# Moving the per-unit transposes of a DLRM interaction kernel from TensorE to a transposing DMA

## The chip, the cores and the metric

The kernel runs on one core of a Trainium2 chip. The metric is the device time of one execution in microseconds (us). TensorE multiplies and transposes, VectorE and ScalarE do element-wise work, GpSimd issues the indirect gathers, and SyncE issues the other transfers; each of the five runs its own instructions in order, and they meet at semaphores.

## The reference, cut to what matters

```python
e = stack([tbl_0[ids[:, 0]], ..., tbl_25[ids[:, 25]]], axis=1)      # 2048 x 26 x 128, fp32
all_emb = concatenate([bottom_output[:, None, :], e], axis=1)       # 2048 x 27 x 128
gram = einsum('bfd,bgd->bfg', all_emb, all_emb)
z = gram[:, triu_i, triu_j]                                         # 351 pairs above the diagonal
h = concatenate([z, bottom_output], axis=1)                         # 2048 x 479
h = maximum(h @ W_top1 + b_top1, 0)                                 # 512
h = maximum(h @ W_top2 + b_top2, 0)                                 # 256
y = h @ W_top3                                                      # 2048 x 1
```

The tables have 1,000 to 125,000 rows of 128 floats.

## The kernel before, in words

The 2,048 samples are 16 tiles of 128, and a tile has four blocks of 32 samples. The steps `b` = 0 to 63 go over the blocks. Two tiles are a group (`n` = 0 to 7).

Every sample needs its 27 feature vectors with the 128 features on the partitions: the tile `XT` holds them, [feature, tile slot, sample, 27 slots]. They come there in three ways.

- *Gathered units.* A unit is 512 rows: one block's 32 samples times 16 tables, or, where a group looks up only 6 tables, one further unit a tile of 128 samples times 4 tables (`j is None`). GpSimd gathers a unit with four indirect transfers of 128 rows (L318) into a slot of `X`, a ring of 7 slots. TensorE transposes it with four transposes (`transposes`, L329) into the one PSUM tile `xt_ps`. ScalarE copies it from there to `XT` (`move_xt`, L471 and L475) and frees `xt_ps`. `xt_full` and `xt_moved` count these steps.
- *Lookups of small tables.* The ten smallest tables lie in SBUF, split into two parts (`tab`), in 8 or 10 chunks of 128 rows. VectorE compares the ids with row numbers and writes one-hot matrices (L496); TensorE multiplies table chunk by one-hot, two products a chunk (L366), into one of two PSUM banks `hot_ps`; ScalarE copies the result to `XT` (`place_hot`, L604). A lookup covers a group (256 samples) and one table. A lookup may start when the one two places before it has been copied away. `HOTS` says how many tables a group looks up: 6 in groups 0 and 4, 10 in the others.
- *The bottom vector* is loaded transposed and copied by ScalarE (`place_bottom`, L613).

TensorE's step `b`: transposes of the units of block b+1 around a first run of lookups, grams of 16 samples (L346), a second run of lookups, grams of 16 samples, then its share of the layers for earlier tiles (L385, L404, L407, L419). The lookups of group n are spread over the eight steps of group n-1; those of group 0 stand before step 0, and the last eight steps have none. The gram of block b waits for the move of its unit (`xt_moved`), and the first gram of a tile for the lookups and the bottom vector.

ScalarE's step `b`: `relus`, moves of the units of block b+1, copies of the lookups that end in step b, at times a bottom copy, and in steps 0 to 3 the splitting of late table pieces. Its order is written out by hand, as are the others'.

SyncE loads table pieces, ids (`load_low_ids`, `load_high_ids`, as soon as the one-hots before them are made), bottom vectors and weights.

Of the kernel before, what the change touches and what calls it, by code (L numbers as in the profile page):

```python
# [27 lines left out]
ROWS = 128  # L28
RING = 7
XTILES = 4  # L30
# [9 lines left out]
GROUPS = TILES // 2  # L40
HOTS = [HOT_BASE, HOT, HOT, HOT, HOT_BASE, HOT, HOT, HOT]
FIRST = [sum(HOTS[:n]) for n in range(GROUPS + 1)]
# [52 lines left out]
def build(nc, table, rows_in, hot_ids, hot_tables, bottom_t, w1, b1, w2, row_vecs, out):  # L95
# [14 lines left out]
    with ExitStack() as ctx:  # L110
# [11 lines left out]
        idx = rows_sb[:, 0:TILES * TILE_COLUMNS]  # L122
        X = sb("X", [P, RING, BLOCKS, D])
        XT = sb("XT", [P, XTILES, P, SLOTS])
        ids_wide = sb("ids_wide", [ROWS, HOT, WIDE], i16)
# [51 lines left out]
        bottom_placed = sem("bottom_placed")  # L177
        xt_full = sem("xt_full")
        xt_moved = sem("xt_moved")
# [56 lines left out]
        def _(sp):  # L236
            LOW = HOT // 2

            def load_low_ids(n):

                if n > 0:
                    sp.wait_ge(onehot_ready, ASKED_AT[FIRST[n - 1] + LOW, 0])
                sp.dma_start(ids_wide[:, 0:LOW, :], hot_ids[n:n + 1, 0:LOW, :].to_broadcast([ROWS, LOW, WIDE])
                             ).then_inc(ids_low_in, 16)
# [34 lines left out]
            load_bottom(0)  # L279
            load_low_ids(1)  # L280
            for q in range(FIRST_PIECE[HOT_BASE], FIRST_PIECE[HOT_BASE + 1]):
                load_piece(q)
            load_high_ids(1)
            for q in range(FIRST_PIECE[HOT_BASE + 1], FIRST_PIECE[HOT]):
                load_piece(q)
            load_bottom(1)
# [3 lines left out]
            sp.dma_start(vec_sb[:], row_vecs.to_broadcast([P, 2, N2])).then_inc(vecs_in, 16)  # L290
            for n in range(2, GROUPS):
                load_low_ids(n)
                load_high_ids(n)
                if n >= BOTTOMS // 2:
                    load_bottom(n)
            sp.wait_ge(prod_done, TILES)
# [4 lines left out]
        def _(pool):  # L301
# [12 lines left out]
            for n, (t, j) in enumerate(UNITS):  # L314
                wait(pool, xt_full, n - RING + 1)
                for k in range(FOUR):
                    column = TILE_COLUMNS * t + (k if j is None else BLOCKS + FOUR * j + k)
                    pool.indirect_dma_start(X[:, n % RING, k, :], None, table,  # L318
                                            bass.IndirectOffsetOnAxis(idx[:, column:column + 1], 0)
                                            ).then_inc(gathered[n % RING], 16)  # L320

        @block.tensor
        def _(pe):
            def transposes(n):

                pe.wait_ge(gathered[n % RING], 16 * FOUR * (n // RING + 1))
                wait(pe, xt_moved, n)
                for k in range(FOUR):
                    mm = pe.transpose(xt_ps[:, P * k:P * (k + 1)], X[:, n % RING, k, :], ident[:])  # L329
                mm.then_inc(xt_full, 1)  # L330

            def gram(b, run):
# [106 lines left out]
            def step(b):  # L439
                for n in UNITS_OF.get(b + 1, [])[:-1]:  # L440
                    transposes(n)
                lookup_run(b, 0)
                for n in UNITS_OF.get(b + 1, [])[-1:]:
                    transposes(n)
                gram(b, 0)
                for run in range(1, RUNS):
                    lookup_run(b, run)
                    gram(b, run)
                mlp(b // BLOCKS, b % BLOCKS)
# [3 lines left out]
            for u in range(HOT_BASE):  # L453
                lookups(0, PRODUCTS[0][u], PRODUCTS[0][u + 1])
                if u >= 3 and u - 3 in UNITS_OF[0]:
                    transposes(u - 3)
            for b in range(TILES * BLOCKS):
# [7 lines left out]
        def move_xt(eng, copy, n):  # L465

            t, j = UNITS[n]
            eng.wait_ge(xt_full, n + 1)
            if j is None:
                wait(eng, gram_full, BLOCKS * (t - XTILES + 1))  # L470
                copy(XT[:, t % XTILES, :, ALWAYS:ALWAYS + SOMETIMES],  # L471
                     xt_ps[:].rearrange("d (s f) -> d s f", f=FOUR)).then_inc(xt_moved, 1)
            else:
                wait(eng, gram_full, BLOCKS * (t - XTILES) + j + 1)
                copy(XT[:, t % XTILES, PAD * j:PAD * (j + 1), 0:ALWAYS].rearrange("d s (k f) -> d s k f", f=FOUR),  # L475
                     xt_ps[:].rearrange("d (k s f) -> d s k f", s=PAD, f=FOUR)).then_inc(xt_moved, 1)

# [115 lines left out]
        def _(act):  # L593
            def moves(b):
                for n in UNITS_OF.get(b, []):
                    move_xt(act, nc.scalar.copy, n)

            def place_hot(i):

# [45 lines left out]
            def step(b):  # L645
# [5 lines left out]
                if j == 2:  # L651
                    place_bottom(t + 1)
                if b < SOMETIMES:
                    u = HOT_BASE + b
# [6 lines left out]
            for u in range(HOT_BASE):  # L661
                for q in range(FIRST_PIECE[u], FIRST_PIECE[u + 1]):
                    split_first(q)
                if u > 0:
                    place_hot(u - 1)
                if u >= 4 and u - 4 in UNITS_OF[0]:
                    move_xt(act, nc.scalar.copy, u - 4)
            place_hot(HOT_BASE - 1)
            act.wait_ge(b1_in, 16)
            place_bottom(0)  # L670
# [60 lines left out]
```

## Time and profile before

| | us |
|---|---|
| runs: median, lowest, highest | 382.87, 382.22, 383.4 |
| profiled execution, its own time | 383.92 |
| its span in the trace | 382.0 |
| mean granted TensorE clock | 0.982 of full speed |

The page gives busy times of each engine, the chain of work that ended last, followed back from the last instruction, and the costliest groups of instructions with their idle time and what ended it. "Issue to landing" of a transfer counts from its issue on the queue to its last byte. PEld is TensorE's weight load, which overlaps PE. Times of the timeline are starts, counted from the start of the span.

### The profile page before, as it was taken

How to read it: one execution, taken by the hardware profiler on the slowest of the kernel's cores; microseconds unless marked ns; L12 is line 12 of the kernel's file. 1: busy time of each engine (PE TensorE's matmuls, PEld its weight loads, DVE VectorE, ACT ScalarE, POOL GpSimd, SP SyncE). 2: the span in 40 equal slices, each digit the busy share in tenths (PEclk: the TensorE clock that was granted, in tenths of full speed). 3: DMA queues.
4: the chain of work that ended last, by engine and by line, in shares of the span. 5: the costliest groups of instructions: out<-in, count | busy, mean ns of one | idle time of the engine just before them, and what ended most of it. 6: DMA issues, size and time to landing. Idle time of an engine off the chain costs nothing.

```text
span 382.0 us, 14045 instructions
## 1 busy us (share of the span) xinstructions
PE 352.3 (92%) x6112; PEld 314.9 (82%) x6112; DVE 260.0 (68%) x781; ACT 118.2 (31%) x218; POOL 263.6 (69%) x281
## 2 busy tenths in 40 slices
PE   0979789999998999989998999989999899999997
PEld 1867779889887998968887998969999799897886
DVE  4999999976675867656547866659675786623232
ACT  3354642333231331313332331323223233132311
POOL 6777777777777777777777777777777777773000
PEclk9999989999998999989999999989999999999999
DMA  6766674331232322221332322322223212121000
GB/s 230 198 150 200 180 257 133 93 92 50 56 100 55 87 57 54 74 57 51 95 98 54 88 57 52 103 57 85 57 55 102 56 50 58 49 57 39 4 2 1
DMA packets 16684, 32.42 MB, mean 85 GB/s; under 512 B 5488, under 2 KB 8176, under 8 KB 16496
## 3 DMA queue, kind: packets, MB, share of 16 engines
q0 software_dynamic: 8704, 17.84, 18.6%
q1 hardware_dynamic: 7920, 13.69, 11.2%
q8 instruction: 48, 0.79, 0.9%
q14 instruction: 12, 0.10, 0.1%
HBM read 31.50 MB, written 0.01 MB: 82 GB/s over the span
## 4 chain that ended last, share of the span: by engine, by line
PE 79%; DVE 17%; DMA 2%; issue 1%; ACT 0%; SPq 0%; ACTq 0%; DVEq 0%
PE hot_ps L366 36%; DVE onehot L496 12%; PE h_ps L407 10%; PE gram_ps L346 10%; PE h_ps L419 9%; PE xt_ps L329 7%; PE h_ps L404 5%; DVE tab L545 3%; PE zt_ps L385 2%; DMA stage_sb<-in_hot_dram 2%; DVE h L535 1%; DVE Z L504 1%; PE hot_ps L407 0%; DMA ids_wide<-in_hot_ids_dram 0%; PE xt_ps L407 0%
## 5 line engine op out<-in xcount | busy, mean ns | idle before, releaser
L318 POOL DMA_INDIRECT X<-in_table_dram,rows_sb x272 | 262.3, 964 | 84.3 <-issue 81.4
L496 DVE TENSOR_SCALAR onehot<-ids_wide,row_value 128x256 fp32r<-128x256 int16 x640 | 197.9, 376 | 84.1 <-PE hot_ps L366 82.8
L366 PE MATMUL hot_ps<-onehot,tab 128*128 128x256 f32 x1280 | 194.3, 300 | 12.6 <-DVE onehot L496 12.3
L366 PEld LDWEIGHTS hot_ps<-onehot,tab 128*128 128x128 f32 x1280 | 169.0, 196 | 19.5 <-issue 12.5
L475 ACT COPY XT<-xt_ps 128x512 f32<-128x512 f32 x64 | 39.0, 609 | 168.5 <-PE xt_ps L329 168.5
L346 PEld LDWEIGHTS gram_ps<-XT 128*27 128x27 f32 x4096 | 40.6, 105 | 21.2 <-issue 12.4
L604 ACT COPY XT<-hot_ps 128x256 f32<-128x256 f32 x72 | 49.6, 689 | 24.9 <-PE hot_ps L366 24.9
L346 PE MATMUL gram_ps<-XT 128*27 128x26 f32 x4096 | 53.5, 190 | 2.5 <-DVE Z L504 1.7
L407 PE MATMUL h_ps<-stage_sb,w_sb 128*128 128x256 f32 (+3 forms) x198 | 45.1, 363 | 0.0
L419 PE MATMUL h_ps<-w_sb,stage_sb 128*128 128x256 f32 x128 | 34.8, 419 | 9.3 <-DVE h L535 9.3
L329 PE MATMUL xt_ps<-ident,X 128*128 128x128 f32 x272 | 41.0, 273 | 2.5 <-ACT XT L471 2.2
L407 PEld LDWEIGHTS h_ps<-stage_sb,w_sb 128*128 128x128 f32 (+1 forms) x198 | 35.7, 191 | 4.3
L419 PEld LDWEIGHTS h_ps<-w_sb,stage_sb 128*128 128x128 f32 x128 | 24.7, 203 | 13.4 <-DVE h L535 10.1
L329 PEld LDWEIGHTS xt_ps<-ident,X 128*128 128x128 f32 x272 | 31.7, 141 | 3.8 <-issue 3.1
L625 ACT ACTIVATE stage_sb<-h_ps,b_sb 128x256 f32<-128x256 f32 (+1 forms) x33 | 13.4, 455 | 49.7 <-PE h_ps L407 46.1
L504 DVE STREAM_TRANSPOSE Z<-gram_ps 128x832 f32<-128x832 f32 x16 | 16.7, 1043 | 7.7 <-PE gram_ps L346 7.7
L404 PE MATMUL h_ps<-bottomT,w_sb 128*128 128x256 f32 (+1 forms) x66 | 21.0, 400 | 0.1
L535 DVE TENSOR_TENSOR h<-h_ps,vec_sb 128x256 f32<-128x256 f32 x16 | 6.7, 416 | 15.8 <-PE h_ps L419 15.8
L633 ACT CAST tab<-stage_sb 128x512 fp32r<-128x512 f32 (+1 forms) x25 | 13.7, 591 | 9.7 <-DMA stage_sb<-in_hot_dram 9.6
L545 DVE TENSOR_TENSOR tab<-stage_sb,tab 128x512 fp32r<-128x512 f32 (+1 forms) x25 | 15.3, 638 | 0.9 <-ACT tab L633 0.9
L526 DVE COPY stage_sb<-zt_ps 128x384 f32<-128x384 f32 x16 | 8.8, 548 | 7.0 <-PE zt_ps L385 6.9
L404 PEld LDWEIGHTS h_ps<-bottomT,w_sb 128*128 128x128 f32 x66 | 9.9, 188 | 1.1 <-ACT stage_sb L625 0.2
(32 smaller groups left out, 59.6 us busy)
## 6 DMA issues: line engine op xcount, KB each, us to landing
ids_wide<-in_hot_ids_dram SPq DMA_DIRECT2D x14, 320.0 KB, 3.7
X<-in_table_dram,rows_sb POOLq DMA_INDIRECT x272
stage_sb<-in_hot_dram SPq DMA_DIRECT2D x15, 256.0 KB, 4.6
stage_sb<-in_hot_dram SPq DMA_DIRECT2D x10, 192.0 KB, 3.2
bottomT<-in_bottom_t_dram SPq DMA_DIRECT2D x8, 128.0 KB, 4.1
w_sb<-in_w_dram SPq DMA_DIRECT2D x1, 1024.0 KB, 7.9
w_sb<-in_w_dram SPq DMA_DIRECT2D x1, 512.0 KB
vec_sb<-in_vecs_dram SPq DMA_DIRECT2D x1, 256.0 KB
```

The costliest lines, as they stand in the source:

```text
L318: pool.indirect_dma_start(X[:, n % RING, k, :], None, table, bass.IndirectOffsetOnAxis(idx[:, column:column + 1], 0)).then_inc(gathered[n ...
L329: mm = pe.transpose(xt_ps[:, P * k:P * (k + 1)], X[:, n % RING, k, :], ident[:])
L346: mm = pe.matmul(gram_ps[PAD * q:PAD * q + SLOTS, group // GROUPS_PER_BANK, at:at + NG], sample, sample[:, 1:SLOTS], start=True, stop=True)
L366: mm = pe.matmul(hot_ps[i % 2][:, 0:WIDE], tab[u][:, part, D * c:D * (c + 1)], onehot[p % ONEHOTS][:, c - PIECE[u][h], :], start=(c == 0 a ...
L404: pe.matmul(h1_bank(g, c), w1_sb[:, len(CHUNKS), P * c:P * (c + 1)], bottomT[:, bottom:bottom + count, :], start=True, stop=False)
L407: mm = pe.matmul(h1_bank(g, c), w1_sb[0:k, j, P * c:P * (c + 1)], ZT[g % 2][0:k, j, 0:count, :], start=False, stop=(j == len(CHUNKS) - 1))
L419: mm = pe.matmul(h2_ps[:, 0:N2], h1T[:, c, P * (t % 2):P * (t % 2 + 1)], w2_sb[:, c, :], start=(c == 0), stop=(c == C1 - 1))
L475: copy(XT[:, t % XTILES, PAD * j:PAD * (j + 1), 0:ALWAYS].rearrange("d s (k f) -> d s k f", f=FOUR), xt_ps[:].rearrange("d (k s f) -> d s ...
L496: compared = dve.tensor_scalar(onehot[p % ONEHOTS][:, c - PIECE[u][h], :], ids_wide[:, u, :], row_value[:, c:c + 1], None, ALU.is_equal)
L504: dve.transpose(Z[:].rearrange("p g (b m) -> p g b m", b=2), gram_ps[:, :, 0:NG * GROUPS_PER_BANK].rearrange("p b (m g) -> p g b m", g=NG) ...
L545: dve.tensor_tensor(tab[u][:, 1, at], stage[q % STAGES][:, 0:at.stop - at.start], tab[u][:, 0, at], ALU.subtract).then_inc(part1, 1)
L604: act.copy(XT[:, at:at + 2, :, hot_slot(u)], hot_ps[i % 2][:, 0:WIDE].rearrange("d (t s) -> d t s", t=2)).then_inc(hot_placed, 1)
```

## The change

The units are no longer transposed by TensorE. ScalarE copies a gathered unit, read as 16-bit words, into `planes`, in which each table's rows have their 128 low words and then their 128 high words (`split_words`). SyncE issues one transposing DMA a unit from `planes` to `turned` (`turn`), both with two slots, and ScalarE's `move_xt` interleaves the words in `XT` again with two copies, one for each half. The ring `X` goes from 7 to 3 slots, and a slot is freed by the split. Group 4 looks up ten tables instead of six, so tiles 8 and 9 lose their extra unit: 66 units instead of 68, 76 lookups instead of 72.

```diff
-RING = 7
+RING = 3
+TURNED = 2
+EARLY = 4
...
-HOTS = [HOT_BASE, HOT, HOT, HOT, HOT_BASE, HOT, HOT, HOT]
+HOTS = [HOT_BASE] + [HOT] * (GROUPS - 1)
...
+        planes = sb("planes", [P, TURNED, BLOCKS, 2, D], i16)
+        turned = sb("turned", [P, TURNED, 2 * BLOCKS, P], i16)
...
         @block.sync
...
+            def turn(n):
+
+                sp.wait_ge(planes_ready, n + 1)
+                wait(sp, xt_moved, n - TURNED + 1)
+                sp.dma_start_transpose(turned[:, n % TURNED, :, :], planes[:, n % TURNED, :, :, :].rearrange("p k h d -> p (k h d)")
+                                       ).then_inc(turned_in[n % TURNED], 16)
...
             load_low_ids(1)
+            turn(0)
+            turn(1)
+            load_high_ids(1)
             for q in range(FIRST_PIECE[HOT_BASE], FIRST_PIECE[HOT_BASE + 1]):
                 load_piece(q)
-            load_high_ids(1)
-            for q in range(FIRST_PIECE[HOT_BASE + 1], FIRST_PIECE[HOT]):
-                load_piece(q)
+            for b in range(1, EARLY):
+                for n in UNITS_OF[b]:
+                    turn(n)
+                for q in range(FIRST_PIECE[HOT_BASE + b], FIRST_PIECE[HOT_BASE + b + 1]):
+                    load_piece(q)
...
-            for n in range(2, GROUPS):
-                load_low_ids(n)
-                load_high_ids(n)
-                if n >= BOTTOMS // 2:
-                    load_bottom(n)
+            for b in range(EARLY, TILES * BLOCKS):
+                for n in UNITS_OF[b]:
+                    turn(n)
+                n = b // (2 * BLOCKS)
+                if b % (2 * BLOCKS) == 0 and 2 <= n + 1 < GROUPS:
+                    load_low_ids(n + 1)
+                if b % (2 * BLOCKS) == 2 and 2 <= n + 1 < GROUPS:
+                    load_high_ids(n + 1)
+                if b % (2 * BLOCKS) == 3 and BOTTOMS // 2 <= n + 1 < GROUPS:
+                    load_bottom(n + 1)
...
         @block.gpsimd
...
-                wait(pool, xt_full, n - RING + 1)
+                wait(pool, planes_ready, n - RING + 1)
...
         @block.tensor
...
-            def transposes(n):
-
-                pe.wait_ge(gathered[n % RING], 16 * FOUR * (n // RING + 1))
-                wait(pe, xt_moved, n)
-                for k in range(FOUR):
-                    mm = pe.transpose(xt_ps[:, P * k:P * (k + 1)], X[:, n % RING, k, :], ident[:])
-                mm.then_inc(xt_full, 1)
...
             def step(b):
-                for n in UNITS_OF.get(b + 1, [])[:-1]:
-                    transposes(n)
                 lookup_run(b, 0)
-                for n in UNITS_OF.get(b + 1, [])[-1:]:
-                    transposes(n)
                 gram(b, 0)
...
         def move_xt(eng, copy, n):
 
             t, j = UNITS[n]
-            eng.wait_ge(xt_full, n + 1)
+            words = XT[:].bitcast(i16).rearrange("d t s (f h) -> d t s f h", h=2)
+            eng.wait_ge(turned_in[n % TURNED], 16 * (n // TURNED + 1))
...
             else:
                 wait(eng, gram_full, BLOCKS * (t - XTILES) + j + 1)
-                copy(XT[:, t % XTILES, PAD * j:PAD * (j + 1), 0:ALWAYS].rearrange("d s (k f) -> d s k f", f=FOUR),
-                     xt_ps[:].rearrange("d (k s f) -> d s k f", s=PAD, f=FOUR)).then_inc(xt_moved, 1)
+                for h in range(2):
+                    moved = copy(words[:, t % XTILES, PAD * j:PAD * (j + 1), 0:ALWAYS, h].rearrange("d s (k f) -> d s k f", f=FOUR),
+                                 turned[:, n % TURNED, h::2, :].rearrange("d k (s f) -> d s k f", f=FOUR))
+            moved.then_inc(xt_moved, 1)
...
         @block.scalar
...
+            def split_words(b):
+                for n in UNITS_OF.get(b, []):
+                    act.wait_ge(gathered[n % RING], 16 * FOUR * (n // RING + 1))
+                    if n >= TURNED:
+                        act.wait_ge(turned_in[n % TURNED], 16 * (n // TURNED))
+                    act.copy(planes[:, n % TURNED, :, :, :],
+                             X[:, n % RING, :, :].bitcast(i16).rearrange("p k (d h) -> p k h d", h=2)
+                             ).then_inc(planes_ready, 1)
...
                 if j == 2:
                     place_bottom(t + 1)
+                split_words(b + 2)
                 if b < SOMETIMES:
...
-                if u >= 4 and u - 4 in UNITS_OF[0]:
-                    move_xt(act, nc.scalar.copy, u - 4)
+                if u == HOT_BASE - 2:
+                    split_words(0)
             place_hot(HOT_BASE - 1)
+            moves(0)
+            split_words(1)
```

## Rows read from the trace of the kernel before

**Rows 1.** The page: span, then busy time, share and instructions of each engine.
```profile
span 382.0 us, 14045 instructions
PE 352.3 (92%) x6112; PEld 314.9 (82%) x6112; DVE 260.0 (68%) x781; ACT 118.2 (31%) x218; POOL 263.6 (69%) x281
```

**Rows 2.** The page: the chain that ended last, by engine and by line.
```profile
PE 79%; DVE 17%; DMA 2%; issue 1%; ACT 0%; SPq 0%; ACTq 0%; DVEq 0%
PE hot_ps L366 36%; DVE onehot L496 12%; PE h_ps L407 10%; PE gram_ps L346 10%; PE h_ps L419 9%; PE xt_ps L329 7%; PE h_ps L404 5%; DVE tab L545 3%; PE zt_ps L385 2%; DMA stage_sb<-in_hot_dram 2%; DVE h L535 1%; DVE Z L504 1%; PE hot_ps L407 0%; DMA ids_wide<-in_hot_ids_dram 0%; PE xt_ps L407 0%
by line: PE hot_ps L366 35.8%; DVE onehot L496 11.9%; PE h_ps L407 10.4%; PE gram_ps L346 10.3%; PE h_ps L419 8.9%; PE xt_ps L329 6.9%; PE h_ps L404 4.7%; DVE tab L545 3.4%; PE zt_ps L385 1.9%; DMA stage_sb<-in_hot_dram 1.5%; issue 0.8%; DV
```

**Rows 3.** Groups by line and form: count, busy us, mean ns of one, idle before.
```profile
L496 DVE TENSOR_SCALAR onehot<-ids_wide,row_value 128x256 fp32r<-128x256 int16 x640 | 197.9, 376 | 84.1 <-PE hot_ps L366 82.8 <-DMA ids_wide<-in_hot_ids_dram 0.5
L604 ACT COPY XT<-hot_ps 128x256 f32<-128x256 f32 x72 | 49.6, 689 | 24.9 <-PE hot_ps L366 24.9
L475 ACT COPY XT<-xt_ps 128x512 f32<-128x512 f32 x64 | 39.0, 609 | 168.5 <-PE xt_ps L329 168.5
L625 ACT ACTIVATE stage_sb<-h_ps,b_sb 128x256 f32<-128x256 f32 x28 | 11.8, 471 | 39.5 <-PE h_ps L407 39.5
L625 ACT ACTIVATE stage_sb<-h_ps,b_sb 128x128 f32<-128x128 f32 x5 | 1.6, 364 | 10.2 <-PE h_ps L407 6.6 <-PE h_ps L419 3.5
```

**Rows 4.** Who waited for whom: us in total, times, longest us.
```profile
ACT XT L475 <- PE xt_ps L329: 168.5, 60, 7.0
```

**Rows 5.** TensorE's timeline in group 4: start us, us, then the work.
```profile
206.77 0.60 PE L329 MATMUL xt_ps<-ident,X 128*128 128x128 f32 x4
207.30 0.42 PE L346 MATMUL gram_ps<-XT 128*27 128x26 f32 x32
207.65 1.58 PE L366 MATMUL hot_ps<-onehot,tab 128*128 128x256 f32 x11
```

**Rows 6.** The chain in order of time: start us, us, what.
```profile
205.62 1.31 PE hot_ps L366 x11
...
209.58 1.50 PE hot_ps L366 x11
...
300.86 1.31 PE hot_ps L366 x11
```

**Rows 7.** ScalarE's timeline in group 4.
```profile
216.11 0.61 ACT L475 COPY XT<-xt_ps 128x512 f32<-128x512 f32 x1 [3.35 <-PE xt_ps L329]
216.61 0.69 ACT L604 COPY XT<-hot_ps 128x256 f32<-128x256 f32 x1
217.61 0.69 ACT L604 COPY XT<-hot_ps 128x256 f32<-128x256 f32 x1 [0.31 <-PE hot_ps L366]
218.05 0.50 ACT L613 COPY XT<-bottomT 128x128 f32<-128x128 f32 x1
```

**Rows 8.** Transfers of the whole span: count, KB each, median us to landing.
```profile
stage_sb<-in_hot_dram SPq DMA_DIRECT2D x15, 256.0 KB, 4.6
...
rows_sb<-in_rows_dram SPq DMA_DIRECT2D x1, 170.0 KB, 2.3
...
out_dram<-y SPq DMA_DIRECT2D x1, 8.0 KB, 1.4
```

**Rows 9.** Transfers from 72 to 344 us, the same columns.
```profile
ids_wide<-in_hot_ids_dram SPq DMA_DIRECT2D x9, 320.0 KB, 3.6
bottomT<-in_bottom_t_dram SPq DMA_DIRECT2D x5, 128.0 KB, 3.6
```

**Rows 10.** The start: lookup copies on ScalarE and the first gram on TensorE.
```profile
22.65 0.67 ACT L604 COPY XT<-hot_ps 128x256 f32<-128x256 f32 x1 [1.97 <-PE hot_ps L366]
30.54 0.67 ACT L604 COPY XT<-hot_ps 128x256 f32<-128x256 f32 x1 [3.19 <-PE hot_ps L366]
32.99 0.42 PE L346 MATMUL gram_ps<-XT 128*27 128x26 f32 x32
```

**Rows 11.** TensorE's timeline at the end: grams of the last steps.
```profile
345.91 0.73 PE L346 MATMUL gram_ps<-XT 128*27 128x26 f32 x64
347.33 0.98 PE L346 MATMUL gram_ps<-XT 128*27 128x26 f32 x64
...
362.45 0.74 PE L346 MATMUL gram_ps<-XT 128*27 128x26 f32 x64
366.82 0.74 PE L346 MATMUL gram_ps<-XT 128*27 128x26 f32 x64
```

**Rows 12.** All gathers: duration ns min, median, max, then first and last start us.
```profile
L318 POOL DMA_INDIRECT X<-in_table_dram,rows_sb x272: 940/944/1320, 3.9 to 347.8; - x136
```

**Rows 13.** Stretches: length, busy us of each engine, granted clock, DMA share, GB/s.
```profile
20.00:30.00 10.00, 7.83 (x58) 6.71 (x57) 9.94 (x30) 4.32 (x9) 7.87 (x8) 1.00 0.67 181
...
40.00:54.00 14.00, 11.82 (x199) 10.80 (x198) 14.00 (x41) 7.17 (x14) 10.65 (x12) 0.88 0.69 197
```

More of the change, by code:

```diff
@@ L177, in build @@
         bottom_placed = sem("bottom_placed")
-        xt_full = sem("xt_full")
+        planes_ready = sem("planes_ready")
+        turned_in = [sem(f"turned_in{s}") for s in range(TURNED)]
         xt_moved = sem("xt_moved")
@@ L454, in _ @@
                 lookups(0, PRODUCTS[0][u], PRODUCTS[0][u + 1])
-                if u >= 3 and u - 3 in UNITS_OF[0]:
-                    transposes(u - 3)
             for b in range(TILES * BLOCKS):
@@ L467, in move_xt @@
             t, j = UNITS[n]
-            eng.wait_ge(xt_full, n + 1)
+            words = XT[:].bitcast(i16).rearrange("d t s (f h) -> d t s f h", h=2)
+            eng.wait_ge(turned_in[n % TURNED], 16 * (n // TURNED + 1))
             if j is None:
                 wait(eng, gram_full, BLOCKS * (t - XTILES + 1))
-                copy(XT[:, t % XTILES, :, ALWAYS:ALWAYS + SOMETIMES],
-                     xt_ps[:].rearrange("d (s f) -> d s f", f=FOUR)).then_inc(xt_moved, 1)
+                for h in range(2):
+                    moved = copy(words[:, t % XTILES, :, ALWAYS:ALWAYS + SOMETIMES, h].rearrange("d (k s) f -> d k s f", k=FOUR),
+                                 turned[:, n % TURNED, h::2, :].rearrange("d k (s f) -> d k s f", f=FOUR))
             else:
                 wait(eng, gram_full, BLOCKS * (t - XTILES) + j + 1)
-                copy(XT[:, t % XTILES, PAD * j:PAD * (j + 1), 0:ALWAYS].rearrange("d s (k f) -> d s k f", f=FOUR),
-                     xt_ps[:].rearrange("d (k s f) -> d s k f", s=PAD, f=FOUR)).then_inc(xt_moved, 1)
+                for h in range(2):
+                    moved = copy(words[:, t % XTILES, PAD * j:PAD * (j + 1), 0:ALWAYS, h].rearrange("d s (k f) -> d s k f", f=FOUR),
+                                 turned[:, n % TURNED, h::2, :].rearrange("d k (s f) -> d s k f", f=FOUR))
+            moved.then_inc(xt_moved, 1)
         @block.vector
```

## The prediction, made before the change was run

> **What bounds the kernel now.** I read the page's busy shares and the chain of waits first [rows 1, 2]. TensorE is busy for 92% of the span and carries 79% of the chain; its lookups alone are 36% of it. VectorE's one-hots are 12%, and ScalarE carries 0%. Next the costliest groups [rows 3] and the waits [rows 4]: ScalarE spends 168.5 us idle in front of its unit copies, waiting for TensorE's transposes. It looks like room for new work, and the question is whether that room can be used in the order in which ScalarE runs. The timeline of TensorE [rows 5] gives the beat: two runs of lookups, two of grams, the transposes of the next unit. From one group's first lookups to those of the group after next, 205.62 to 300.86 us [rows 6], 16 steps take 95.2 us, 5.95 us a step.
>
> **What TensorE gains and pays.** Four transposes hold it from 206.77 to 207.30 us, 0.53 us a unit [rows 5]; the chain puts 6.9% of the span, 26.4 us, on them [rows 2]. All go. Added are four lookups in group 4, tables of 10 chunks, two products a chunk: 80 matmuls. Eleven take 1.50 us on the chain [rows 6], 0.136 us each, so 10.9 us. TensorE's balance is 26.4 - 10.9 = 15.5 us to the good, and its step falls from 5.95 to about 5.4 us. Group 4 is no longer short. VectorE makes 40 more one-hots at 376 ns, beside TensorE's work. SyncE's and GpSimd's queues are below.
>
> **What ScalarE gets.** Before: one copy a unit, 609 ns. After: a split of 1,024 words, then two moves of 512 words. A 16-bit copy is not in the trace. Relu takes 364 ns for 128 and 471 ns for 256 elements [rows 3], 0.84 ns an element, so 1,024 cost 364 + 896 x 0.84 = 1.1 us. A move has the element count of today's unit copy, also written in runs of four: 609 ns, and the next copy starts 0.50 us after it [rows 7]. I take 1.1 for the split and 1.0 for two moves. Nothing excludes a price for lone 16-bit words in each 4-byte cell. The nearest rows are copies that scatter lone elements: the lookups' copy takes 689 ns where Relu takes 471 for as many [rows 3], 218/256 = 0.85 ns an element. Charged on all 2,048 words that is 1.7 us a unit, the upper end; no price at all is the lower, and I take it because today's unit copy scatters runs of four without one.
>
> **The wait that the change makes.** In step b ScalarE now does: moves of unit b+1, copies of the lookups that ended, split of unit b+2; and step b+1 begins with the moves of unit b+2 (after at most two Relus). Only the split releases `turn` on SyncE, and only the landing of that transfer releases the moves. ScalarE runs in order, so it stands still for the whole flight. Behind the moves are queued the copies of the next lookups, which TensorE waits for two lookups later, and the next split. `turned` has two slots, but with this order one unit at a time is in flight. So per step:
>
> moves 1.0 + 1.25 lookup copies at 0.45 (217.61 to 218.05 us, [rows 7]; 70 copies over 56 steps) = 0.56 + a quarter of a bottom copy 0.13 + split 1.1 + handovers, estimated 0.1 = 2.9 us, plus the flight L.
>
> The Relus and, in steps 0 to 3, the table splits lie inside the flight and cost nothing.
>
> **The flight.** No transfer of SBUF to SBUF or through the transposing path is in the trace. One unit is 128 x 1,024 x 2 bytes = 256 KB. Bounds: 8 KB takes 1.4 us from issue to landing and 170 KB in an empty machine 2.3; 256 KB in the crowded start takes 4.6 [rows 8]. In the steady stretch, with the gathers' traffic beside it, 320 KB takes 3.6 us and 128 KB takes 3.6 too [rows 9]: same queue, same stretch, and size hardly matters. I take 3.6 for L.
>
> In the Trainium skill, "DMA: Bandwidth & Descriptors", section "Latency and other measured facts", an effective 261 GB/s is measured for DMA transposes. By that the bytes would take 1.0 us, L would be some 2.4 us over the 8 KB row, and the time would be 383 us. "VectorE: DVE Perf Modes", section "The three transpose paths", speaks against the change: 1,309 ns for a 128 x 128 block by DMA against 390 on TensorE. Eight blocks in turn would be 10.5 us, and the time 892 us. No row of before decides between these two.
>
> **The sum.** Step: 2.9 + 3.6 = 6.5 us, against TensorE's 5.4: ScalarE and the transfer set the pace. Start: the two splits of block 0 follow the lookup copy of 22.65 us [rows 10] and end at 25.3; both transfers land before the copy of 30.54 us. Then come four moves (2.0 us), the split of unit 2 and the bottom copy: `turn(2)` is issued at 34.1, against a first gram at 32.99 us before [rows 10], and the moves of block 1 start at 34.1 + L = 37.7. From there 55 steps of 6.5 give 395.2; tile 1 has one extra unit (split, two moves, a second transfer behind the first): 2.6, so 397.8 for block 56. In the last eight steps there are no lookups. Before, they ran at TensorE's pace, 1.4 to 4.4 us from gram to gram [rows 11]; now the loop still holds each for 6.5 - 0.56 = 5.9: seven more are 41.6, to 439.4. Then the moves (1.1) and the old ending, from the last gram at 366.82 to 382.0 us [rows 11], 15.2: 455.7. The profiled execution took 383.92 us for a span of 382.0, 1.9 more: 457.6. It lies 1.05 above the median, so I forecast **457 us**, a fifth slower. As a formula: 51 + L + 62 x (2.9 + L + a), a being the extra price of 16-bit words.
>
> **The other queues.** GpSimd's 272 gathers start from 3.9 to 347.8 us, 1.27 us apart [rows 12], 5.1 a unit. The ring of 3 ties gather n to split n-3; at 6.5 us a step it keeps up. On SyncE, `turn(2)` stands ahead of the pieces of hot table 7: issued from 34.5 us, the last lands 1.3 + 4.6 later, at 40.4, when ScalarE asks for them behind its split in step 1 (37.7 + 2.8), so that they cost nothing while the loop binds. The transposes also stand ahead of the ids: the low ids of a group now go out behind the split two steps ahead of their first lookup, instead of half a group ahead, and land 3.6 us later, about when that lookup could start. One-hots then come late by 1 to 2 us a group; TensorE's 1.1 us of slack a step covers that, and without the cover it is at most 7 x 2 = 14 us. The clock was granted at 1.00 (2.4 GHz) in a stretch where TensorE was busy 78% and at 0.88 in one with 84% [rows 13]; at 5.4 of 6.5 us (83%) I charge nothing.
>
> **Rivals.**
> 1. *Short flight, loop and TensorE level.* With L under 2.5 us, steps are TensorE's 5.4: step 55 ends near 334.8 and the split of unit 57 at 334.3. Then seven flights and six loops without lookups remain: 334.3 + 7L + 6 x 2.34 + 18.2 (moves, ending, and the 1.9) = 366.5 + 7L. At L = 2.3 that is 382.6. For it: the 170 KB row. Against: it ran alone, where here the gathers run beside.
> 2. *Faster.* The same with L from 1.4 to 2.2: 376.7 to 382. Place: the last eight steps; it decides at L = 2.25, below which the 15.5 us on TensorE are kept in part. At the low end the gathers bind: four units from 334.3 at 5.08 us, landing 1.4, split, flight, moves and ending give 375.3 + L. Only the 8 KB row speaks for such a flight.
> 3. *Blocks in turn.* If a unit moves as eight blocks one after another, each at least the 1.4 us of the 8 KB row, L is 11.2 and the time 51 + 11.2 + 62 x 14.1 = 936 us. Against: large transfers in the trace show no such sum.
>
> **How the numbers follow.** A single measurement of this kernel tells 0.3% from no change. The likeliest case, the loop with L of 2.5 to 4.6 us and up to 1.7 us more on ScalarE, gets 0.77; the short flight level with TensorE 0.10 (half of it within 0.3%); faster 0.06; blocks in turn, or all prices at their upper end together, 0.07. The likeliest case runs from 51 + 2.6 + 62 x 5.5 = 395 to 51 + 4.6 + 62 x 8.35 = 573 (L of 4.6 and half the word price; or L of 3.6 with all of it, 563). The range takes in most of the short flight: 386 to 575, leaving about one in ten on either side. Faster 0.06, same 0.05, slower 0.89.
>
> **What would show it.** In the profile after: ScalarE's moves waiting for the DMA of `turned` about 62 times, some 3 us each; TensorE's busy share near 75%, its grams waiting for ScalarE; the chain of waits going in turn through DMA and ScalarE with about 6.5 us a step to the last block, and 5.9 in the last eight. Splits of 1.1 and moves of 0.6 us would confirm ScalarE's prices. Wrong would be a flight under 2.5 us, or splits of 2 us and over; if TensorE stays above 90%, the loop does not bind.

## The result, and the profile after

The changed kernel takes 563.13 us (median of 10 runs, 557.42 to 565.72) against 382.93 us before, a ratio of 1.466 [1.461, 1.472]. The direction was as forecast, the size was not: 457 us had been expected, 74 us more; it is 180 us more. Ratios here and below leave out runs over 1.5% above the fastest of their kernel; the fifth and the eighth experiment had such runs, and their traces are of them.

The page of the kernel after, which answers to [rows 1, 2]: span, busy times, and the chain by engine and by line.

```profile
span 560.2 us, 13960 instructions
PE 384.8 (69%) x5920; PEld 336.1 (60%) x5920; DVE 265.4 (47%) x821; ACT 233.7 (42%) x352; POOL 270.1 (48%) x273
DMA 42%; ACT 22%; PE 16%; DVE 10%; issue 7%; SPq 2%; ACTq 0%; DVEq 0%
DMA turned<-planes 36%; ACT planes L615 9%; DVE onehot L508 8%; ACT XT L486 7%; PE hot_ps L380 6%; DMA ids_wide<-in_hot_ids_dram 5%; PE h_ps L433 5%; ACT XT L625 4%; PE h_ps L421 3%; SPq L248 1%; DVE tab L557 1%; PE gram_ps L360 1%; PE h_ps L418 1%; DMA stage_sb<-in_hot_dram 1%; ACT XT L481 1%
```

TensorE has left the chain (79% before, 16% now) although no engine is full: DMA and ScalarE hold 64% of it while ScalarE is busy for 42% of the span. A chain through two units that are both half idle is a chain of handovers.

The groups on ScalarE, which answer to [rows 3], and the waits, which answer to [rows 4].

```profile
L486 ACT COPY XT<-turned 128x512 int16<-128x512 int16 x128 | 100.6, 863 | 238.0 <-DMA turned<-planes 238.0
L615 ACT COPY planes<-X 128x1024 int16<-128x1024 int16 x66 | 70.3, 1069 | 0.0
L625 ACT COPY XT<-hot_ps 128x256 f32<-128x256 f32 x76 | 48.6, 680 | 43.4 <-PE hot_ps L380 43.4
```
```profile
ACT XT L486 <- DMA turned<-planes: 238.0, 62, 6.2
...
DVE onehot L508 <- DMA ids_wide<-in_hot_ids_dram: 70.2, 12, 11.7
...
PE h_ps L433 <- DVE h L547: 46.9, 6, 9.6
```

The first wait is the forecast one, 62 times, 3.8 us each. The second and third were 0.5 and 9.3 us in all before.

An ordinary step, from ScalarE's and SyncE's timeline (start us, us, work, in brackets the idle time before it).

```profile
319.20 1.55 ACT L486 COPY XT<-turned 128x512 int16<-128x512 int16 x2 [4.42 <-DMA turned<-planes]
...
320.60 0.66 ACT L625 COPY XT<-hot_ps 128x256 f32<-128x256 f32 x1
...
321.04 1.07 ACT L615 COPY planes<-X 128x1024 int16<-128x1024 int16 x1
...
322.14 1.62 SPq L248 DMA_TRANSPOSE turned<-planes  x1
...
326.55 1.55 ACT L486 COPY XT<-turned 128x512 int16<-128x512 int16 x2 [4.44 <-DMA turned<-planes]
```

Moves 1.40 (319.20 to 320.60), one lookup copy 0.44, split 1.07, flight (from the end of the split to the start of its moves) 4.44, sum 7.35 us, which is the step. The structure is the predicted one; two of its terms are not.

A long step, in the chain in order of time.

```profile
229.89 1.23 SPq L248
231.18 4.54 DMA ids_wide<-in_hot_ids_dram
235.74 2.26 DVE onehot L508 x9
238.11 2.97 DVE onehot L508 x11
241.47 3.78 PE h_ps L433 x8
245.25 1.76 PE hot_ps L380 x11
248.64 1.11 ACT planes L615
249.76 4.84 DMA turned<-planes
```

The ids go out behind a transfer on SyncE's queue (the first row), 4.5 us later VectorE makes 20 one-hots in a row, and only then the layer-3 work that stands behind them. TensorE's layer 2 waits for that, the lookups stand behind layer 2, ScalarE's lookup copy waits for them, and the next split stands behind the copy. From one unit's moves to the next it is 12.5 to 14.1 us here instead of 7.4, once in each of the groups 2 to 6.

The start, on SyncE's queue and on ScalarE.

```profile
56.06 8.32 SPq L270 DMA_DIRECT2D stage_sb<-in_hot_dram  x3
...
64.43 0.91 SPq L279 DMA_DIRECT2D bottomT<-in_bottom_t_dram  x2
...
65.38 0.57 SPq L305 DMA_DIRECT2D w_sb<-in_w_dram  x1
66.00 0.43 SPq L306 DMA_DIRECT2D w_sb<-in_w_dram  x1
66.47 0.43 SPq L307 DMA_DIRECT2D vec_sb<-in_vecs_dram  x1
...
67.00 8.09 SPq L248 DMA_TRANSPOSE turned<-planes  x2
78.01 2.19 ACT L481 COPY XT<-turned 128x512 int16<-128x512 int16 x2 [13.92 <-DMA turned<-planes]
```

The two units of tile 1's first block were split by 62.7 us. Their transfers stood behind three table pieces and then behind 1.8 MB of weights, and the first landed at 78.

**Where the 104.5 us went** (span 560.2 against a forecast of 455.7), by the starts of the moves, for block 4 those of its second unit, rounded:

| stretch | forecast | measured | over |
|---|---|---|---|
| to the moves of block 1 | 37.7 | 41.3 | 3.6 |
| block 1 to 4, with the extra unit | 22.1 | 38.7 | 16.6 |
| block 4 to 56: 52 steps | 338 (6.5 each) | 416.3 | 78.3 |
| of that, 5 long steps of 13.5 beyond a step of 7.4 | | | 30.5 |
| of that, all 52 steps at 7.42 beyond 6.5 | | | 47.8 |
| block 56 to 63 | 41.6 | 45.5 | 3.9 |
| ending | 16.3 | 18.3 | 2.0 |

### The profile page after: what moved, and what is told of

Its sections match the earlier page's. It is cut to its first block, busy times and chain, and to the rows that moved or that the text cites. A ratio compares the mean times of both kernels' runs of the same rounds, so it can differ in the third digit from the quotient of the medians.

```text
span 560.2 us, 13960 instructions
## 1 busy us (share of the span) xinstructions
PE 384.8 (69%) x5920; PEld 336.1 (60%) x5920; DVE 265.4 (47%) x821; ACT 233.7 (42%) x352; POOL 270.1 (48%) x273
## 2 busy tenths in 40 slices
DMA packets 86125, 49.46 MB, mean 88 GB/s; under 512 B 75056, under 2 KB 77616, under 8 KB 85936
## 4 chain that ended last, share of the span: by engine, by line
DMA 42%; ACT 22%; PE 16%; DVE 10%; issue 7%; SPq 2%; ACTq 0%; DVEq 0%
DMA turned<-planes 36%; ACT planes L615 9%; DVE onehot L508 8%; ACT XT L486 7%; PE hot_ps L380 6%; DMA ids_wide<-in_hot_ids_dram 5%; PE h_ps L433 5%; ACT XT L625 4%; PE h_ps L421 3%; SPq L248 1%; DVE tab L557 1%; PE gram_ps L360 1%; PE h_ps L418 1%; DMA stage_sb<-in_hot_dram 1%; ACT XT L481 1%
## 5 line engine op out<-in xcount | busy, mean ns | idle before, releaser
L340 POOL DMA_INDIRECT X<-in_table_dram,rows_sb x264 | 268.8, 1018 | 254.9 <-ACT planes L615 191.3
L508 DVE TENSOR_SCALAR onehot<-ids_wide,row_value 128x256 fp32r<-128x256 int16 x680 | 202.8, 366 | 197.6 <-PE hot_ps L380 118.4
L380 PE MATMUL hot_ps<-onehot,tab 128*128 128x256 f32 x1360 | 231.4, 322 | 94.5 <-ACT XT L625 81.2
L380 PEld LDWEIGHTS hot_ps<-onehot,tab 128*128 128x128 f32 x1360 | 199.8, 216 | 107.1 <-ACT XT L625 88.8
L486 ACT COPY XT<-turned 128x512 int16<-128x512 int16 x128 | 100.6, 863 | 238.0 <-DMA turned<-planes 238.0
L433 PE MATMUL h_ps<-w_sb,stage_sb 128*128 128x256 f32 x128 | 40.0, 467 | 46.9 <-DVE h L547 46.9
L615 ACT COPY planes<-X 128x1024 int16<-128x1024 int16 x66 | 70.3, 1069 | 0.0
L421 PE MATMUL h_ps<-stage_sb,w_sb 128*128 128x256 f32 (+3 forms) x198 | 56.9, 435 | 0.0
L421 PEld LDWEIGHTS h_ps<-stage_sb,w_sb 128*128 128x128 f32 (+1 forms) x198 | 44.7, 238 | 7.8
L418 PE MATMUL h_ps<-bottomT,w_sb 128*128 128x256 f32 (+1 forms) x66 | 26.2, 486 | 1.7 <-ACT stage_sb L646 1.6
L547 DVE TENSOR_TENSOR h<-h_ps,vec_sb 128x256 f32<-128x256 f32 x16 | 6.7, 419 | 20.4 <-PE h_ps L433 20.4
L481 ACT COPY XT<-turned 128x512 int16<-128x512 int16 x4 | 4.5, 1242 | 13.9 <-DMA turned<-planes 13.9
```

The source lines that it names most:

```text
L340: pool.indirect_dma_start(X[:, n % RING, k, :], None, table, bass.IndirectOffsetOnAxis(idx[:, column:column + 1], 0)).then_inc(gathered[n ...
L380: mm = pe.matmul(hot_ps[i % 2][:, 0:WIDE], tab[u][:, part, D * c:D * (c + 1)], onehot[p % ONEHOTS][:, c - PIECE[u][h], :], start=(c == 0 a ...
L418: pe.matmul(h1_bank(g, c), w1_sb[:, len(CHUNKS), P * c:P * (c + 1)], bottomT[:, bottom:bottom + count, :], start=True, stop=False)
L421: mm = pe.matmul(h1_bank(g, c), w1_sb[0:k, j, P * c:P * (c + 1)], ZT[g % 2][0:k, j, 0:count, :], start=False, stop=(j == len(CHUNKS) - 1))
L433: mm = pe.matmul(h2_ps[:, 0:N2], h1T[:, c, P * (t % 2):P * (t % 2 + 1)], w2_sb[:, c, :], start=(c == 0), stop=(c == C1 - 1))
L486: moved = copy(words[:, t % XTILES, PAD * j:PAD * (j + 1), 0:ALWAYS, h].rearrange("d s (k f) -> d s k f", f=FOUR), turned[:, n % TURNED, h ...
```

## The experiments

They were made four, four and three at a time, each time beside the kernel before (medians of 383.2 to 384.2 us). The third, ninth and tenth are single runs; ten runs of the changed kernel spread from 557.4 to 565.7 us.

**1. The ids sooner.**

```diff
-                if b % (2 * BLOCKS) == 0 and 2 <= n + 1 < GROUPS:
-                    load_low_ids(n + 1)
-                if b % (2 * BLOCKS) == 2 and 2 <= n + 1 < GROUPS:
+                if b % (2 * BLOCKS) == 5 and n + 2 < GROUPS:
+                    load_low_ids(n + 2)
+                if b % (2 * BLOCKS) == 1 and 2 <= n + 1 < GROUPS:
                     load_high_ids(n + 1)
```

> SyncE's queue alone is changed: the low ids of a group go out behind the transfer of a block three steps sooner in the eight, the high ids one step sooner. Theory Q (the long steps, some 13.4 us against 7.4 once in eight steps, come from ids that stand behind the transfers on SyncE's queue; VectorE waits for them in order, with the layer-3 work of an earlier tile behind): the five long steps of about 6 us and one of 2 us vanish, 33 us, and the time is about 530 us. Theory S (the long step belongs to the layers, which TensorE does at that place whatever the ids do): no change, 560 to 565 us.

Measured: 543.2 us, 1.416 [1.410, 1.422]. The wait of the one-hots for ids falls from 70.2 to 1.6 us, and no step after block 4 is longer than 9.6 us.

```profile
DVE onehot L508 <- DMA ids_wide<-in_hot_ids_dram: 1.6, 1, 1.6
```

Theory Q holds; the gain is 20 us and not 33, since the other steps grew from 7.4 to about 7.7 us. ScalarE's waits for transfers are 249.7 us instead of 238.0; why the other steps grew was not separated.

**2. The split ahead of the moves.**

```diff
                 relus(t, j)
+                split_words(b + 2)
                 moves(b + 1)
...
-                split_words(b + 2)
```

> ScalarE's order alone is changed: in step b the split of unit b+2 stands ahead of the moves of unit b+1, so that a transfer flies while ScalarE does the moves and lookup copies. Theory L (a step is the serial sum of moves, lookup copies, split and a flight of 4.4 us in which ScalarE stands still): the step falls from 7.4 us to TensorE's 5.4 to 5.8 us; with the long steps and the slow start left in, 445 to 480 us. Theory D (the transfers themselves are the limit: two in flight slow each other, or a transfer holds the DMA engines some 4 us): the flight grows as the step shrinks, the step stays near 7 us, 540 to 565 us. If the gathers bind, with three slots freed only by the split, the step is 5.1 us or more and GpSimd no longer waits.

Measured: 431.3 us, 1.127 [1.121, 1.134]: 132 us for the place of one line. ScalarE and SyncE in this kernel:

```profile
299.01 1.09 ACT L615 COPY planes<-X 128x1024 int16<-128x1024 int16 x1
...
299.99 1.60 ACT L486 COPY XT<-turned 128x512 int16<-128x512 int16 x2
300.13 1.68 SPq L248 DMA_TRANSPOSE turned<-planes  x1
...
301.44 0.69 ACT L625 COPY XT<-hot_ps 128x256 f32<-128x256 f32 x1
301.89 1.09 ACT L615 COPY planes<-X 128x1024 int16<-128x1024 int16 x1
...
303.01 1.23 SPq L248 DMA_TRANSPOSE turned<-planes  x1
304.48 1.59 ACT L486 COPY XT<-turned 128x512 int16<-128x512 int16 x2 [1.50 <-DMA turned<-planes]
```

The moves at 299.99 wait for nothing, and 1.50 us are left of the next flight. The transfer issued at 300.13 lands at 304.48 and the next is issued at 303.01, so two fly at once; the first takes 4.35 us, no longer than in an ordinary step above. Where ScalarE still waits for one, 28 times, the median flight is 4.98 us, so some take longer here. But the step between two units shrinks to 5.3 us in the median: theory L holds, theory D falls. The gain lies above the range that L gave. Two things beside the loop changed: the wait of TensorE's lookups for their copies falls from 81.2 to 20.0 us, and the granted clock rises from 0.81 to 0.92, with TensorE busy 82% instead of 69% (means of stretches at 1.2 and 2.4 GHz). What each is worth was not separated.

**3. Half the blocks.** The low words are not transferred; both moves read the high words.

```diff
-        planes = sb("planes", [P, TURNED, BLOCKS, 2, D], i16)
+        planes = sb("planes", [P, TURNED, 2, BLOCKS, D], i16)
...
-                sp.dma_start_transpose(turned[:, n % TURNED, :, :], planes[:, n % TURNED, :, :, :]...
+                sp.dma_start_transpose(turned[:, n % TURNED, 0:BLOCKS, :], planes[:, n % TURNED, 1, :, :]...
```

> Leaves out the transposing of the low words: four blocks of 128 x 128 words a unit are transferred instead of eight, and both moves read the high words, so that the low half of each float is a copy of its high half. Theory F (the flight is nearly all fixed latency, as the rows of before suggested for transfers of 128 to 320 KB): flight 4.2 to 4.4 us, time 550 to 563 us. Theory B (the flight grows with the blocks, some 0.3 to 0.4 us a block over a fixed part of 1.4 us): flight 2.8 to 3.2 us, 62 steps shorter by 1.2 to 1.6 us, time 465 to 490 us.

Measured: 518.7 us in one run, between the two ranges. A step of it:

```profile
299.15 1.08 ACT L615 COPY planes<-X 128x1024 int16<-128x1024 int16 x1
...
300.26 2.08 SPq L248 DMA_TRANSPOSE turned<-planes  x1
...
303.73 1.55 ACT L486 COPY XT<-turned 128x512 int16<-128x512 int16 x2 [3.50 <-DMA turned<-planes]
```

The flight, taken from the end of a split to the start of its moves where ScalarE waited, is 3.43 us in the median against 4.26 with eight blocks; its floor, seen many times over, is 2.46 against 3.10. Neither theory holds as put: 0.16 us a block in the floor, over a fixed part of about 1.8.

**4. All three** (ids sooner, split ahead, weights from ScalarE's queue).

```diff
-            sp.dma_start(w1_sb[:], w1).then_inc(w1_in, 16)
-            sp.dma_start(w2_sb[:], w2).then_inc(w2_in, 16)
-            sp.dma_start(vec_sb[:], row_vecs.to_broadcast([P, 2, N2])).then_inc(vecs_in, 16)
...
+                if b == 0:
+                    act.dma_start(w1_sb[:], w1).then_inc(w1_in, 16)
+                if b == 2:
+                    act.dma_start(w2_sb[:], w2).then_inc(w2_in, 16)
+                    act.dma_start(vec_sb[:], row_vecs.to_broadcast([P, 2, N2])).then_inc(vecs_in, 16)
```

> The ids sooner, the split ahead, and the three weight loads (1.8 MB, which stand ahead of the transfers of unit 5 on SyncE's queue) issued from ScalarE's queue in steps 0 and 2. If the excess is the serial loop, the ids and the weights and nothing else: about 550 us less 110 for the loop, 33 for the ids and 12 for the weights, 385 to 415 us, with TensorE busy over 90% in the middle. If the transfers are the limit (theory D): 500 to 520 us. If the gathers bind with three slots: TensorE near 85%, 415 to 440 us.

Measured: 400.6 us, 1.047 [1.042, 1.052], as the first case had it; TensorE is busy for 95% of the stretch from 90 to 340 us. Alone, the ids, the split ahead and the weights (first, second and fifth run) gave back 20, 132 and 12 us, 164 in all; together they give back 162.5.

**5. The weights alone** (the diff of the fourth run on the changed kernel).

> The changed kernel, with the three weight loads alone taken off SyncE's queue and issued from ScalarE's, in steps 0 and 2. Theory W (the step of 21.9 us around the extra unit of tile 1 is long since its two transfers fly behind 1.8 MB of weights): that step falls by 8 to 12 us, time about 552 us. Theory P (it is long since the transfers stand behind table pieces, which wait for VectorE, which waits for ScalarE): it falls by under 4 us, time 558 to 563 us.

Measured: 551.0 us, 1.433 [1.423, 1.443]. The step around the extra unit falls from 21.9 to 13.6 us. Theory W holds for these 8 us; where the other 4 came out was not separated. 13.6 is still far above an ordinary step, and theory P's part is tested by the eighth run. The loads are on another queue here and also earlier, at 32 and 52 us instead of 65; which of the two counts was not separated.

**6. The ten lookups of group 4, in the kernel before** (the line of `HOTS` alone).

> The kernel before, with the ten lookups of group 4 alone. The prediction's price: 80 matmuls at 0.136 us, 10.9 us, less two units' transposes and moves, 1.1 us: 392 to 394 us. Rival: the lookups fill idle time of the short steps, which GpSimd's gathers set: no change, 382 to 385 us.

Measured: 391.6 us, 1.019 [1.012, 1.026], 7.4 us more; the rival falls. The price of 10.9 less 1.1, 9.8 us, lies at the upper end of the interval (4.7 to 10 us).

**7. The same with the ring of 3** (`RING = 3`).

> The same with the ring of 3 slots. If a short ring costs only where steps are shorter than a unit's gathers (5.08 us), that is in the last eight steps: 4 to 12 us above the run with the ring of 7. If three slots already starve the steady stretch: 20 us and more above it. If it costs nothing: within 2 us of it.

Measured: 400.2 us, 1.041 [1.034, 1.049], 8.6 us above the sixth: the first case. From block 56 to block 63 the moves take 27.5 us instead of 20.4 in the sixth run. These two lines of the change thus cost about 16 us before any unit is transposed by DMA.

**8. The fourth run, with the first turns ahead of the table pieces.**

```diff
             for b in range(1, EARLY):
-                for n in UNITS_OF[b]:
+                for n in UNITS_OF[b] * (b == 1) + UNITS_OF[b + 1]:
                     turn(n)
...
             for b in range(EARLY, TILES * BLOCKS):
-                for n in UNITS_OF[b]:
+                for n in UNITS_OF[b] * (b > EARLY):
                     turn(n)
```

> All three edits of the run with 400.6 us, and in the first blocks the transfer of block b+1 stands on SyncE's queue ahead of the table pieces of block b, instead of behind those of block b-1. Theory P (the first four steps take 8 to 10 us each since a transfer stands behind pieces that wait for ScalarE's own later work): block 4 is moved at about 60 us instead of 70.9, time 388 to 392 us, still above the kernel before. Rival (the one-hots and table splits of VectorE set the first steps): within 3 us of 400.6. If the rest is no longer on the path and the whole saving on TensorE comes out: under 383 us.

Measured: a ratio of 1.018 [1.009, 1.027], which is 391 us; all four runs lie between 390.3 and 397.9 us. Block 4 is moved at 63.3 us instead of 70.9. From there to block 56 a step takes 5.45 us, the 5.4 that the prediction gave TensorE. With the same lookups and ring, the transposes on TensorE (seventh run, 398.7 to 401.0 us) take 2.3% longer by this ratio; the slowest run here is 0.8 us below the fastest there.

**9. No gathers after the third unit.** Later units are split from the rows that lie in the slots.

```diff
-            for n, (t, j) in enumerate(UNITS):
+            for n, (t, j) in enumerate(UNITS[:RING]):
...
-                    act.wait_ge(gathered[n % RING], 16 * FOUR * (n // RING + 1))
+                    act.wait_ge(gathered[n % RING], 16 * FOUR)
```

> Leaves out the gathers after the first three units; all later units are split from the rows that lie in the three slots. Everything else is the changed kernel. Theory G (a flight is 3.1 us by itself, and the 1.1 to 1.3 us above that in the median come from gathers that fly at the same time, since the split releases both): the flight is 3.1 us in nearly every step, 62 x 1.2 = 70 us less, about 490 us. Theory I (the flight of some 4.3 us belongs to the transfer and its issue behind ScalarE's split): 4.2 to 4.4 us as before, 550 to 563 us.

Measured: 510.5 us in one run. Its moves as a group:

```profile
L486 ACT COPY XT<-turned 128x512 int16<-128x512 int16 x128 | 101.0, 867 | 177.9 <-DMA turned<-planes 177.9
```

The median flight is 3.11 us, and ScalarE waits 177.9 us for transfers instead of 238.0. Theory G holds: 3.1 us is the transfer's own, the 1.15 us above it come from gathers. In the changed kernel the end of a split lets both start at once, the transfer and the gather that refills the slot. The time fell by 53 us and not by 70. In the trace of the changed kernel, 14 of the 62 flights that its moves waited for take 3.1 to 3.2 us, and at most two gathers start in each of them; the other 48 take 4.0 us and more, and three or four start in each. Forty-eight times 1.15 us is 55 us, about what came out. One of the 14, where GpSimd starts a single gather:

```profile
366.52 1.07 ACT L615 COPY planes<-X 128x1024 int16<-128x1024 int16 x1
...
367.87 3.27 POOL L340 DMA_INDIRECT X<-in_table_dram,rows_sb  x1 [3.71 <-ACT planes L615]
370.69 1.56 ACT L486 COPY XT<-turned 128x512 int16<-128x512 int16 x2 [3.10 <-DMA turned<-planes]
...
371.44 0.94 POOL L340 DMA_INDIRECT X<-in_table_dram,rows_sb  x1 [0.31 <-issue]
```

**10. Moves that write neighbouring words.** Both halves of each float are high words.

```diff
-                    moved = copy(words[:, t % XTILES, PAD * j:PAD * (j + 1), 0:ALWAYS, h].rearrange("d s (k f) -> d s k f", f=FOUR),
-                                 turned[:, n % TURNED, h::2, :]...
+                    moved = copy(XT[:].bitcast(i16)[:, t % XTILES, PAD * j:PAD * (j + 1), 0:2 * ALWAYS].rearrange("d s (k e) -> d s k e", e=2 * FOUR)[:, :, :, FOUR * h:FOUR * (h + 1)],
+                                 turned[:, n % TURNED, 1::2, :]...
```

> The moves write the high words alone, in runs of four neighbouring words instead of one word in each 4-byte cell, so that both halves of each float are high words of two tables' rows. Element counts and reads are the same. Theory C (the price of a move, 0.86 us against 0.61 for the same count of floats, comes from lone 16-bit words in 4-byte cells): 0.60 to 0.65 us each, 62 x 0.5 = 31 us less, 525 to 540 us. Theory R (it comes from 16-bit operands or from reading SBUF and not PSUM): 0.86 us as before, 555 to 565 us.

Measured: 548.4 us in one run, with this group of moves:

```profile
L486 ACT COPY XT<-turned 128x512 int16<-128x512 int16 x128 | 73.1, 619 | 243.4 <-DMA turned<-planes 243.4
```

619 ns instead of 863: theory C holds for the price. The time fell by 15 us and not 31. The two moves of a unit take 1.14 us together instead of 1.56, which is 26 us over 62 steps; the median flight grew to 4.42 us and ScalarE's wait for transfers by 5.4 us. Where the rest went was not separated, in a single run.

**11. A ring of 5 for one one-hot buffer** (`RING = 5`, `ONEHOTS = 4`, on the eighth run).

> The run with the turns of the first blocks put forward (about 391 us), with a ring of 5 gather slots instead of 3, paid for in SBUF with four one-hot buffers instead of five. If the gathers set the last eight steps (28 us from the move of block 56 to that of block 63, against 17 before): 382 to 387 us. If the one-hot buffers are then the bound: 393 us and more. If ScalarE's 3.4 us of work a step sets the last steps: 389 to 393 us.

Measured: 391.3 us, 1.023 [1.014, 1.031], in the third range. From block 56 to block 63 it takes 23.1 us, against 27.9 in the trace of the eighth run, 26.9 in that of the fourth, and 21.5 in the kernel before (the expectation's 17 is the time from block 57). So the gathers are part of the bound there. Up to block 56 the traces of this run and the eighth lie within 1 us (347.8 and 346.9 us); the traced execution of the eighth is 4.9 us longer, all of it in the last steps. Other executions of the eighth take 390 to 392 us, as long as this one, and have no trace, so what the longer ring gains on them is open. A longer ring with all five one-hot buffers was not tried. No version beats the kernel before.

## Why the prediction was wrong

- **The loop**: right. ScalarE stands still for each flight, TensorE falls below 70% busy, and undoing the serial order alone takes back 132 us (second run). The forecast's signs of the loop appeared: 62 waits, DMA and ScalarE alternating in the chain. Its sizes did not: 3.8 us a wait for "some 3 us each", steps of 7.4 for 6.5, moves of 0.86 for 0.6.
- **The flight, "same queue, same stretch, and size hardly matters. I take 3.6 for L"**: failed, in size. It is 4.26 us in the median. By itself the transfer takes 3.1 (ninth run), below the 3.6; the gathers add 1.15 us. The rows of the steady stretch [rows 9] were taken beside gathers too, but they are of ordinary loads; that a transposing transfer takes as long beside gathers was carried over without a row. The ids take longer in the changed kernel as well, 4.4 us from issue to landing against 3.6 in [rows 9]; why was not separated. And size matters: half the blocks take 0.64 us off the floor.
- **The moves**: a term mis-sized. A second move starts 0.7 us after the first, not 0.50, so two cost 1.40. In the tenth run it starts 0.53 us after. The price of lone 16-bit words, put at nothing for a, is 0.25 us a move (tenth run); the split, which reads lone words, came out as forecast (1.07 for 1.1).
- **"One-hots then come late by 1 to 2 us a group; TensorE's 1.1 us of slack a step covers that ... at most 7 x 2 = 14 us"**: failed in kind. The delay of the ids was seen, but VectorE waits 5.9 us each time (70.2 us in 12 waits) and not 1 to 2, and it was priced as if only one-hots waited. Behind them on VectorE stands layer 3, for which TensorE's layer 2 waits, and behind that the lookups, their copies and the next split. A long step costs 6 us in the chain, 30.5 in all; moving the ids gives back 20 (first run).
- **The start**: failed too. Of the table pieces it says "they cost nothing while the loop binds", and the three weight loads between the turns of blocks 3 and 4 were not looked at. They cost 12 us (fifth run), and the pieces about 8 where the loop no longer binds (block 4 moved at 63.3 us instead of 70.9, eighth run against fourth).
- **TensorE's balance**: the four lookups more and two units fewer, forecast as 9.8 us, cost 7.4 (sixth run), with 9.8 still inside the interval; the step of 5.4 us is 5.45 in the eighth run. The gathers' ring "keeps up" while the loop binds; without the loop it costs 8.6 us, in the last eight steps above all (seventh run).
- **The clock**: charged with nothing. Its mean was 0.72 from 72 to 144 us, with TensorE busy 57%, and 0.83 from 216 to 288 us, with 79%, mixed of 1.2 and 2.4 GHz; in the kernel before it was 0.98 in both, with TensorE busy 96% and 98%.

```profile
72.00:144.00 72.00, 41.14 (x696) 36.27 (x696) 32.08 (x100) 31.38 (x45) 32.71 (x33) 0.72 0.42 86
...
216.00:288.00 72.00, 56.77 (x890) 50.03 (x888) 38.31 (x122) 31.07 (x47) 37.79 (x37) 0.83 0.39 78
```

  A lookup product takes 322 ns instead of 300. How much of the long steps is due to that was not separated.
- **The rivals**: none took place. No flight came under the 2.5 us of the first two: the shortest in the changed kernel is 3.09. Of the two rules weighed, the rate of 261 GB/s in "DMA: Bandwidth & Descriptors", "Latency and other measured facts" of the Trainium skill gave 2.4 us, and an undisturbed flight is 3.1. The 1,309 ns a block of "VectorE: DVE Perf Modes", "The three transpose paths" of the Trainium skill do not add up over eight blocks: a further block costs 0.16 us.

So the sum missed by 104 us for two reasons of about equal weight. By the table, some 52 us lie in ordinary steps (47.8 and 3.9), from two terms, flight and moves, that were a fifth too small together. Some 47 (30.5 and 16.6) lie where SyncE's queue was re-ordered, which was priced at nothing for ids and pieces and not looked at for the weights. That 563 us lies inside the stated range, and that "L of 3.6 with all of it, 563" gives just this figure, is luck: the word price is near 0.4 us a unit and not the 1.7 of that case, and the range has no term for the queue.

## What to carry to other kernels

When work moves from an engine to a transfer, write down the order of the engine that feeds it and the engine that takes from it: if they are the same engine and the next feed stands behind the taking, the whole flight is paid every time, and one line's place was worth 132 us here. When a queue gets new waits, follow each thing behind them to the last engine that stands in order: late ids cost not the one-hots but the layers and copies queued behind them. A latency read from the trace holds for the traffic it was read in; ask what else the same release will start.

## What the runs showed of the hardware that was not expected

- A transposing DMA holds SyncE's sequencer for 1.23 us in the median of the changed kernel (4.0 behind the weights), table pieces for 0.43, bottom vectors for 0.53 and ids for 0.57; with half the blocks it is 1.19 (third run).
- An undisturbed flight of 128 x 1,024 words from SBUF to SBUF is 3.1 us, the shortest of half as many 2.46 (third run). With at most two gathers of 128 rows starting in it, it stays at 3.1 to 3.2 us; with three or four it is 4.0 us and more.
- ScalarE's copy of 512 16-bit words takes 863 ns when each goes alone into a 4-byte cell and 619 ns in runs of four (tenth run). The split, which reads every second word and writes runs, takes 1,069 ns for 1,024.
- The transfers raise the DMA packets from 16,684 to 86,125, most of them under 512 bytes; the packets of the queue that SyncE's transfers use take 29% of the DMA engines' time instead of 11%.
